# Moving three pieces of TensorE's work within a pipeline step of a convolution, attention and MLP kernel

## The diff under test

TensorE's order within a step of `layers` changes, and no other engine's. Keys times values goes from the end of the step to between restoring and centring (except in the four steps in which a pair is finished, where it stays at the end, as its bank still holds the products of the pair before). The first half of keys and values goes from behind the MLP's output to ahead of it, behind centring; the second half stays behind it. The steps from TAIL on aren't touched.

```diff
+                def keys_and_values(step, a):
+                    if (task := chunk(step, A_KV)) is not None:
+
+                        c, b = task, task % 2
+                        pe.wait_ge(LN[ATTN]["normed"], c + 1)
+                        take(KV_BANKS[a], S["kv_copied"], 2 * c + a + 1)
+                        for j in range(PARTS // 2):
+                            part = (a * PARTS // 2 + j) * PART
+                            last = pe.matmul(psum[0:PART, KV_BANKS[a], j * 2 * WIDE:(j + 1) * 2 * WIDE],
+                                             normed[:, c % RING, part:part + PART], w_kv[:].rearrange("c j e -> c (j e)"),
+                                             start=True, stop=True)
+                        last.then_inc(S["kv"], 1)
+
+                def keys_times_values(step):
+                    if (task := chunk(step, A_VK)) is not None:
+
+                        c, b = task, task % 2
+                        pe.wait_ge(S["kv_copied"], 2 * c + 2)
+                        if c % CHUNKS == 0 and c > 0:
+                            pe.wait_ge(S["mix_copied"], 2 * (c // CHUNKS))
+                        for j in range(PARTS):
+                            k = c % CHUNKS
+                            last = pe.matmul(psum[0:WIDE, VK_BANK, 0:WIDE], keys_values[:, b, j, 1, :],
+                                             keys_values[:, b, j, 0, :], start=(k == 0 and j == 0),
+                                             stop=(k == CHUNKS - 1 and j == PARTS - 1))
+                        last.then_inc(S["vk"], 1)
...
                         restore(step)
+                        if finished(step) is None:
+                            keys_times_values(step)
                         if (task := chunk(step, A_CENTRE)) is not None:
...
+                        keys_and_values(step, 0)
                         if (task := chunk(step, A_OUT)) is not None:
...
                             last.then_inc(S["mlp"], 1)
-                        if (task := chunk(step, A_KV)) is not None:
...
+                        keys_and_values(step, 1)
                         if (task := chunk(step, A_HIDDEN)) is not None:
...
-                        if (task := chunk(step, A_VK)) is not None:
...
+                        if finished(step) is not None:
+                            keys_times_values(step)
```

## What the kernel has to compute

```python
# x: (8, 48, 56, 56) float32
x = x + nnmf_conv2d(relu(layernorm_cf(x)), w_nnmf)        # 25 iterations; first part of the kernel
xl = transpose(x, (0, 2, 3, 1))
xl = xl + gelu(layernorm_last(xl) @ w1 + b1) @ w2 + b2     # "MLP", 48 -> 192 -> 48
t = tokens(xl)                                             # 8 images x 3136 tokens x 48
n = _ln_t(t)                                               # "ATTN" layer norm
q, k, v = split(n @ Wqkv + bqkv)                           # 6 heads of 8
t = t + (q @ k.T * 8 ** -0.5) @ v @ Wff + bff              # no softmax, so k.T @ v is summed first
t = t + qlinear(relu(qlinear(_ln_t(t), W1, b1)), W2, b2)   # "FFN", values rounded to 8 and 16 bit floats
```

## Baseline

| | |
|---|---|
| kernel, median of 3 runs | 3312.93 us |
| profiled execution | 3316.03 us, span 3314.3 us |
| TensorE (PE) busy | 3162.8 us, 95% |
| VectorE (DVE) busy | 2785.5 us, 84% |
| ScalarE (ACT) busy | 2178.6 us, 66% |
| GpSimd (POOL) busy | 1772.8 us, 53% |
| 3000 to 3100 us of the span | PE 89.52, DVE 71.52, ACT 86.42, POOL 36.96 us busy; granted TensorE clock 1.00 |

### Profiler output for the unedited kernel

One profiled execution on the slowest core, in us unless ns is written; L12 is line 12 of the kernel. 1 busy time (PEld: TensorE's weight loads), 2 busy tenths in 40 slices (PEclk: granted clock), 3 DMA queues, 4 the chain that ended last, 5 costly groups with the idle time before them and its releaser, 6 DMA issues. The chain is left out here.

```text
span 3314.3 us, 48382 instructions
## 1 busy us (share of the span) xinstructions
PE 3162.8 (95%) x16286; PEld 2622.4 (79%) x16286; DVE 2785.5 (84%) x3432; ACT 2178.6 (66%) x3018; POOL 1772.8 (53%) x1194
## 2 busy tenths in 40 slices
PE   6899999999999999999999999999999998598887
PEld 3678888888888888888888888888888887355553
DVE  4689989999999988999999998999999998457766
ACT  4556666666666666666666666666666665588885
POOL 4455555555555555555555555555555554343331
PEclk9899999999999999999999999999999999799998
DMA  6011111111111111111111111111111112411101
GB/s 125 12 20 20 20 19 19 19 19 19 19 20 19 20 19 19 19 19 19 19 19 20 19 20 19 19 19 19 19 19 20 19 23 56 68 30 22 23 15 30
DMA packets 99122, 80.80 MB, mean 24 GB/s; under 512 B 43702, under 2 KB 98302, under 8 KB 99070
## 3 DMA queue, kind: packets, MB, share of 16 engines
q1 hardware_dynamic: 90814, 79.77, 15.3%
q10 hardware_dynamic: 8256, 0.38, 0.2%
HBM read 19.85 MB, written 14.49 MB: 10 GB/s over the span
## 5 line engine op out<-in xcount | busy, mean ns | idle before, releaser
L312 POOL TENSOR_TENSOR ratio_lo<-ratio,ratio_hi 120x784 fp32r<-120x784 f32 x400 | 690.8, 1748 | 702.0 <-ACT ratio_hi L505 702.0
L327 POOL TENSOR_TENSOR h_lo<-h,h_hi 120x784 fp32r<-120x784 f32 x384 | 659.5, 1736 | 447.1 <-ACT h_hi L546 447.1
L108 PE MATMUL banks<-ratio_hi,taps_hi 120*96 120x392 f32 x2400 | 837.1, 349 | 24.1 <-DVE group_sum L622 11.4
L108 PE MATMUL banks<-ratio_lo,taps_hi 120*96 120x392 f32 x2400 | 834.8, 348 | 0.0
L108 PE MATMUL banks<-ratio_hi,taps_lo 120*96 120x392 f32 x2400 | 833.1, 347 | 0.0
L108 PE MATMUL banks<-h_hi,taps_hi 120*96 120x392 f32 x2316 | 801.3, 346 | 0.0
L108 PE MATMUL banks<-h_lo,taps_hi 120*96 120x392 f32 x2316 | 800.7, 346 | 0.0
L108 PE MATMUL banks<-h_hi,taps_lo 120*96 120x392 f32 x2316 | 797.2, 344 | 0.0
L505 ACT ACTIVATE ratio_hi<-ratio 120x784 fp32r<-120x784 f32 x400 | 322.2, 853 | 712.8 <-DMA ratio<-ratio 708.5
L591 DVE SCALAR_TENSOR_TENSOR banks<-banks,rinv 96x784 f32<-96x784 f32 x384 | 375.8, 979 | 160.7 <-ACT rinv L486 160.7
L108 PEld LDWEIGHTS banks<-ratio_hi,taps_hi 120*96 120x96 f32 x2400 | 389.5, 162 | 78.9 <-issue 28.5
(11 more groups left out here) (186 smaller groups left out, 3733.9 us busy)
## 6 DMA issues: line engine op xcount, KB each, us to landing
ratio<-ratio SPq DMA_DIRECT2D x400, 63.0 KB
h<-h SPq DMA_DIRECT2D x384, 63.0 KB
xn<-x_scratch SPq DMA_DIRECT2D x32, 147.0 KB
h_scratch<-h SPq DMA_DIRECT2D x64, 73.5 KB
h_in<-h_scratch SPq DMA_DIRECT2D x16, 294.0 KB, 5.9
out<-result SPq DMA_DIRECT2D x16, 294.0 KB, 3.9
x_in<-in_x SPq DMA_DIRECT2D x16, 168.0 KB, 5.1
x_scratch<-in_x SPq DMA_DIRECT2D x8, 294.0 KB, 6.5
```

Source lines behind the costliest of these rows:

```text
L108: last = pe.matmul(out, T[taps][:, kind, t, :], v[:, g * BLOCKS:(g + 1) * BLOCKS, at:at + SIDE], start=(n == 0), stop=(n == 3 * TAPS - 1))
L312: pool.tensor_tensor(inner_half(ratio_lo, k), rows_of(half(ratio[:, n % 2], k)), inner_half(ratio_hi, k).bitcast(F32), ALU.subtract).then_ ...
L327: pool.tensor_tensor(inner_half(h_lo, k), rows_of(half(h[:, n], k)), inner_half(h_hi, k).bitcast(F32), ALU.subtract).then_inc(S["h_lo_read ...
```

## Forecast, written ahead of the run

No engine is full; waits in TensorE's order and ScalarE's wait bound full steps. Full steps' 14 us and early steps' 6 us make 20 us of 3313, so 3293 us, range 3284 to 3306.

## On the chip

New time over old: 0.995, so faster.

The kernel takes 3297.91 us (median of five runs, 3293.52 to 3300.32) where the kernel before took 3314.29 us in the same comparison: a ratio of 0.995, interval 0.9938 to 0.9962, so 16.4 us less. Two pieces of TensorE's work have moved: keys times values, and the first half of keys and values. The first centring, which comes behind the convolutions, whose code is the same, starts at 2839.11 us in the profile before and at 2840.43 us after; all of the gain is behind that.

A forecast was written before the change was run, and what follows sets the result against it.

The forecast's parts named there:

- What bounded a full step: Full step of the layers, 13.44 us: no engine full, two TensorE holes of 0.75 us, one ScalarE hole of 1.36 us.
- The main cause: Full steps: keys times values leaves the stretch ScalarE waits for and fills the hole before centring, about 0.7 us a step.
- centring would be 0.05 to 0.1 us later: Full steps: keys times values, filling the hole before centring, delays centring by 0.05 to 0.1 us.
- the half of keys and values gives little in full steps: Hole before the MLP's output: filling it gives little, as hidden matmuls need the normalised chunk, whose chain is no shorter.
- The count of full steps: Layers' full steps: some 20 at 0.7 us each, 14 us.
- The early steps: Early steps, gelu waiting 0.77 us: the half moved ahead starts hidden matmuls sooner, some 12 steps at 0.5 us, 6 us.
- The end: Steps at the end of the layers: claimed to stay as they are.
- The other side: Full steps: centring and MLP's output delayed by 0.8 us, 0.4 us lost in 20 steps, 3321 us; slower by over 0.2%: 0.04.

## Review

### Why the prediction was right, and what in it was off

I had forecast 3293 us, 20 us less than before, within 3284 to 3306, and the kernel took 3297.9 us, 16.4 less (15.4 when it was run again). The direction and the main mechanism were as forecast. The shares of the stages were not, that their errors nearly cancelled is luck, and one link of the chain that sets a full step was misread.

**What bounded a full step: right.** I had said that no engine was full, that TensorE had two holes of 0.75 us (before centring, and before the MLP's output) and ScalarE one of 1.36 us. The step was 13.42 us and is 12.69 us. TensorE's matmuls run in their written order, so a wait at one of them holds back work that could already go; in the new trace the same keys times values run inside what was the wait. The Trainium skill, "TensorE: Matmul & The Clock Gate", section "Step-by-step: what each phase is for", says that matmuls stay in program order and only weight loads are pulled ahead. By that rule moving ready work up is the way to use such a hole, and the trace agrees.

**The main cause: right.** In full steps the gain is keys times values, taken out from between the hidden matmuls and the FFN's output and put into the hole before centring. With that piece moved alone, a full step took 12.70 us and the stretch of 13 chunks 166.65 us, the same as with the whole change (before 174.65). With only the half of keys and values moved, the same stretch took 175.22 us. And the place counts: put right behind the FFN's output, keys times values gave ScalarE its input as early (wait 0.57 us), but the step was 13.30 us with the 0.75 us hole before centring back. I had forecast that centring would be 0.05 to 0.1 us later; it wasn't: restoring to centring took 1.57 us before and after. Piece by piece, a full step before is 2.46 us from the rounding of the FFN's output to restoring, 1.57 to centring, 5.27 to the hidden matmuls, 3.42 to the FFN's output and 0.70 to its rounding, 13.42 us together; after, the third is 5.33 us and the fourth 2.63 us, and the sum 12.69 us.

**That the half of keys and values gives little in full steps: right, but for another reason than I gave.** Its hole went and a wait of 0.68 us for VectorE's Newton step came, a few microseconds later in the same step. The hidden matmuls started no sooner behind centring (5.33 us, before 5.27). I had said that they need the MLP's normalised chunk, which VectorE starts 0.85 us ahead of them. They don't need that one: TensorE's hidden stage works one chunk behind VectorE's norm, so its input was started a step earlier, 14.3 us ahead of them before the change and 13.6 us after. What holds them is the Newton step ahead of that norm: it frees the bank that the second half of keys and values writes, and the hidden matmuls stand behind this half in TensorE's order. With keys and values back in their old place the second hole of 0.75 us was back and the step still 12.70 us, because this path is as long.

**The count of full steps: off.** I had put 20 full steps at 0.7 us, 14 us. Measured from chunk 1 to 14 of the FFN's output it is 8.1 us: 13 steps, of which the two in which a pair is finished keep keys times values at the end and gain 0.03 us each, and eleven gain about 0.73 us. Centring ends with step 32 while the FFN's last stage begins with step 19, so only 14 steps have every stage of TensorE's; the 20 was mis-sized, and the long steps could have been counted in the profile before.

**The early steps: too small.** I had put 12 steps at 0.5 us, 6 us. It is 10.3 us: up to chunk 1 the layers take 166.38 us instead of 176.65. With the half of keys and values moved alone it was 9.1 us of this, with keys times values alone 1.2 us. The count of 12 was right for the half: seven steps of 9.20 us became 8.45, the whole 0.75 us of the hole, because TensorE had no other wait there, and the five steps behind them, in which the first pair is finished and the attention's and the FFN's stages begin, gained 0.58 to 0.76 us each. The 0.5 was mis-sized: I had taken less than the gelu's wait of 0.77 us for the gain, when the engine that set the step was TensorE.

**The end: left out.** The errors in full and early steps, 6 us too much and 4 us too little, nearly cancelled by luck (18.4 us gained by chunk 14, where I had 20). I had taken the end for unchanged. Between chunks 14 and 20 it is, by the sum: 58.85 us before and 58.81 after. Behind it, in code that the change doesn't touch, one trace of the changed kernel took 1.3 us more than before and the other 0.8 us less, with the granted clock at 0.50 for 10 us in the first. Over that last stretch the clock was 0.80 before, and 0.78 and 0.83 in the two traces after. The Trainium skill's page "TensorE: Matmul & The Clock Gate", section "What's actually happening", has it that the clock is at its low level by default and that activity releases it; the trace agrees as far as it goes: the clock fell in a wait of 1.30 us, behind steps with single waits of 1.66 and 1.03 us. The same wait of 1.30 us with the clock still at 1.00 behind it stands in the trace of the kernel that keeps the old order behind the last centring. With that old order kept the kernel took 3292.5 us beside 3295.8 with the whole change, in runs that overlap: that this order makes the clock fall earlier is neither shown nor ruled out.

**The other side, a delay that reaches the end: didn't come.** I had priced it at 3321 us, for keys times values delaying centring by its full 0.8 us. The hole took all of it. What it would have cost is seen in the run that put the piece behind the FFN's output, where restoring came 0.61 us later in each step.

### What to carry to other kernels

When an engine with a fixed order has a hole in each step, don't ask only whether some work fits in: ask from which stretch it is taken. Work pays if it leaves the loop that sets the step and enters a wait of that loop; a piece moved from one wait's shadow into another, as the half of keys and values in full steps, gives nothing there. The same move is worth different things in the different phases of a pipeline, so count the steps of each phase in the trace and multiply by phase, and look at the steps in which an exception holds.

### What the runs showed of the hardware

VectorE's relu and cast, which lie on the chain that sets a full step of the changed kernel (the Newton step comes right behind them), and its norm take longer when GpSimd works beside them. In full steps of the changed kernel, the timeline of both engines:

```profile
3114.58 0.78 DVE L1357 TENSOR_SCALAR z<-y,cols 128x392 f16<-128x392 f16 x3
3115.43 1.02 POOL L953 TENSOR_TENSOR scaled<-t,std 112x392 f32<-112x392 f32 x1 [2.13 <-ACT std L998]
3115.47 1.62 DVE L1363 CAST act<-z 128x1176 fp8e5<-128x1176 f16 x1
3117.54 1.01 POOL L953 TENSOR_TENSOR scaled<-t,std 112x392 f32<-112x392 f32 x1 [1.09 <-ACT std L998]
3117.59 1.39 DVE L1309 SCALAR_TENSOR_TENSOR normed_mlp<-std_newton,scaled 112x392 f32<-112x392 f32 x1
```

and with keys times values behind the FFN's output:

```profile
3117.82 1.61 DVE L1357 TENSOR_SCALAR z<-y,cols 128x392 f16<-128x392 f16 x3
3118.05 1.02 POOL L953 TENSOR_TENSOR scaled<-t,std 112x392 f32<-112x392 f32 x1 [2.13 <-ACT std L998]
3119.53 0.77 DVE L1363 CAST act<-z 128x1176 fp8e5<-128x1176 f16 x1
3120.16 1.02 POOL L953 TENSOR_TENSOR scaled<-t,std 112x392 f32<-112x392 f32 x1 [1.09 <-ACT std L998]
3120.81 0.79 DVE L1309 SCALAR_TENSOR_TENSOR normed_mlp<-std_newton,scaled 112x392 f32<-112x392 f32 x1
```

The cast takes 0.77 us alone and 1.62 us when it starts 0.04 us behind a GpSimd operation; it ends 0.64 us behind that operation's end (3116.45 to 3117.09). Where GpSimd starts while the relus still run (3118.05 us), these three take the 0.8 us instead, so relu and cast together, from the start of the first to the next VectorE operation, take 2.4 us in both (3114.58 to 3117.00, and 3117.82 to 3120.22) against 1.55 us for the two alone. The norm is recorded with 1.39 or 0.79 us, where the same operation has 0.57 us with GpSimd idle. The Trainium skill, "SBUF — State Buffer", section "SBUF: two separate sides", says that VectorE and GpSimd share a pair of ports as an exclusive lock: beside a GpSimd operation, a VectorE operation that has two inputs in SBUF, or works in a mode with two ports, is blocked until the other's ends if it comes second. These rows agree to some 0.14 us: the cast ends 0.64 us and the norm 0.43 and 0.42 us behind GpSimd's recorded end, where they take 0.77 and 0.57 us alone. It did not decide this change, as the kernel before has the same rows (cast 1.61 us, norm 1.39 us). By estimate, 2.4 less 1.55 us, relu and cast lose some 0.85 us of each full step so; what the step would gain without it no run here shows.

The norm's 1.39 us delays no matmul of its step: the hidden matmuls start at 3118.51 us, while it still runs, as they work on the chunk before.
